# Backward sums of the first 448 segments inside flow's loop, and a node network padded to 128 x 128

## The edit

The edges are split at segment 448 (448 x 512 = 229,376 edges). The first 64 partitions of the tally count the early edges, the others the late ones, and `block_tables` makes two tables instead of one. `backward_rows` has an early and a late part, with zero rows behind each. `flow` runs its first pairs of steps as before; then `jump_ahead` moves the ranks to the late part, SyncE waits until the early rows are sent, and from the next pair on each step also loads, compares, multiplies and adds one chunk of 1024 early rows. An odd number of early chunks gets one more empty chunk, so that the split falls between pairs. `backward_sums` reads the late part alone. The tally starts after the eighth turn of the first convolution, on indices loaded there. In `node_mlp` both weights are padded with zeros to 128 rows, the hidden weight to 128 columns too (the bias row makes the row of ones), and the sums stand in the 128-row `YHF`.

```diff
+SQ = 7
+EARLY_ROWS = 64
+EARLY_SEGS = SQ * EARLY_ROWS
+EA1 = EARLY_SEGS * CH
+EB = E - EA1
...
+def shared_turns(engine, loops, step, last=None, between=None):
+    pairs = 1 + engine.snap(engine.value_load(loops[0:1, 11:12], min_val=MIN_PAIRS - 1, max_val=MAX_PAIRS - 1))
+    shared = engine.snap(engine.value_load(loops[0:1, 9:10], min_val=MIN_SHARED, max_val=MAX_SHARED))
+    for u in range(2):
+        step(0, u, None)
+    with engine.Fori(1, pairs) as i:
+        for u in range(2):
+            step(i, u, None)
+    if between is not None:
+        between()
+    for u in range(2):
+        step(pairs, u, None)
+    for u in range(2):
+        step(pairs + 1, u, 0)
...
+    with engine.Fori(1, shared) as c:
+        for u in range(2):
+            step(pair(c), u, c)
...
 # flow, SyncE
+            def load_sums(c, u):
+                off = sp.value_load(crow_off[0:1, bass.ds(2 * c + u, 1)], min_val=0, max_val=EA1)
+                if started(c):
+                    sp.wait_ge(csum_done[u], c)
+                    plain(sp, go)
+                sp.dma_start(crows[u].rearrange("p t w -> p (t w)"),
+                             bwd_dram[bass.ds(off, CHS), :].rearrange("(p t) w -> p (t w)", t=TS)).then_inc(cloaded[u], 16)
...
 # flow, VectorE, in keys(i, u, c): between the one-hot of the step and the wait for its ranks
+                if c is not None:
+                    if started(c) or u:
+                        k, v = before(c, u)
+                        add_sums(k, v, before(i, u)[0])
+                    dve.wait_ge(clo_ready[u], c + 1)
+                    if started(c):
+                        dve.wait_ge(csum_done[u], c)
+                    nc.vector.tensor_tensor(chot[u], cols_p[:, P:2 * P].unsqueeze(1).to_broadcast([P, TS, P]),
+                                            clo[u][:, :].unsqueeze(2).to_broadcast([P, TS, P]), ALU.is_equal).then_inc(chot_ready[u], 1)
...
 # flow, TensorE, in hidden(i, u, c): ahead of the wait for the gathered rows
+            def early_sums(c, u, i):
+                pe.wait_ge(chot_ready[u], c + 1)
+                pe.wait_ge(added[u], 2 * i)
+                for j in range(TS):
+                    last = nc.tensor.matmul(sum_p[u][0:FW, P:2 * P], crows[u][:, j, 0:FW], chot[u][:, j, :], start=(j == 0), stop=(j == TS - 1))
+                last.then_inc(csum_done[u], 1)
...
+                if c is not None:
+                    early_sums(c, u, i)
                 pe.wait_ge(gathered[u], (i + 1) * 16 * T)
...
 # node_mlp
-                    nc.tensor.matmul(hid_p[g % HIDS][0:H, 0:n * P], wh[:, :], F[:, b * P:(b + n) * P],
+                    nc.tensor.matmul(hid_p[g % HIDS][:, 0:n * P], wh[:, :], F[:, b * P:(b + n) * P],
...
-                                                wt["wn2"][:, 0:C], start=True, stop=True)
+                                                wn2_h[:, :], start=True, stop=True)
```

More of the change, by code:

```diff
@@ L145, in build @@
         less_first = sb("less_first", [P, NCT])
-        off_s, blk_s, less_first_s = sb("off_s", [1, NCS], I32), sb("blk_s", [1, NCS], I32), sb("less_first_s", [P, NCS])
+        spare_z = NB1 * 2 * H
+        off_s, blk_s = (Z[0:1, spare_z + n * 2 * NCS:spare_z + (n + 1) * 2 * NCS].bitcast(I32) for n in range(2))
+        less_first_s = Z[:, spare_z + 4 * NCS:spare_z + 6 * NCS]
+        shared_at = spare_z + 6 * NCS
+        shared_rows = [Z[:, shared_at + u * TS * BW:shared_at + (u + 1) * TS * BW].rearrange("p (t w) -> p t w", t=TS) for u in range(2)]
+        shared_at += 2 * TS * BW
+        shared_hot = [Z[:, shared_at + u * CHS:shared_at + (u + 1) * CHS].rearrange("p (t w) -> p t w", t=TS) for u in range(2)]
+        shared_at += 2 * CHS
+        jump = Z[:, shared_at:shared_at + NB1]
         first = [sb(f"first{k}", [P, NB1]) for k in range(2)]
-        loops = sb("loops", [P, 8], I32)
+        loops = sb("loops", [P, 12], I32)
         flags = sb("flags", [P, 1], I32)
@@ L505, in block_tables @@
         sem = Semaphores(nc, own, tag)
[L506 to L512, removed]
+        tot, first, num, nch, upto, cfirst, obase = (sb1(n, [P, 2, NB1]) for n in (
+            "tot", "first", "num", "nch", "upto", "cfirst", "obase"))
+        zero = sb1("zero", [P, NB1])
+        num_i, num_j, turn_i = sb1("num_i", [P, 2, NB1], I32), sb1("num_j", [P, 2, NB1], I32), sb1("turn_i", [P, 1], I32)
+        cid = sb1("cid", [P, CQ])
+        blk, off, less_first = (sb1(n, [P, 2, CQ]) for n in ("blk", "off", "less_first"))
+        cmp = sb1("cmp", [P, 2, CQ, NB1])
+        blk_i, off_i = sb1("blk_i", [P, 2, CQ], I32), sb1("off_i", [P, 2, CQ], I32)
+        total_p, late_p, turned_p, joined_p = (own.enter_context(nc.psum_tensor(f"{tag}_{n}", [P, 512], FP32))
+                                               for n in ("total_p", "late_p", "turned_p", "joined_p"))
         wf2_t = sb1("wf2_t", [H, H + 1])
@@ L541, in _ @@
[L541 to L552, removed]
@@ L559, in _ @@
-            link(nc.vector.tensor_scalar(off_i[:, :], off[:, :], float(E), None, ALU.min))
-            nc.vector.tensor_copy(blk_i[:, :], blk[:, :]).then_inc(tables, 1)
+            link(nc.vector.tensor_copy(tot[:, 0, :], total_p[:, 0:NB1]))
+            link(nc.vector.tensor_copy(tot[:, 1, :], late_p[:, 0:NB1]))
+            link(nc.vector.tensor_copy(first[:, :, 1:NB1], tot[:, :, 0:NB]))
+            link(nc.vector.tensor_tensor(num[:, :, :], tot[:, :, :], first[:, :, :], ALU.subtract))
+            link(nc.vector.tensor_scalar(num_i[:, :, :], num[:, :, :], float(ch - 1), None, ALU.add))
@@ new lines, in _ @@
+            link(nc.vector.tensor_scalar(num_j[:, :, :], num_i[:, :, :], ch.bit_length() - 1, None, ALU.arith_shift_right))
+            link(nc.vector.tensor_copy(nch[:, :, :], num_j[:, :, :]))
+            for s in range(2):
+                link(nc.vector.tensor_tensor_scan(upto[:, s, :], nch[:, s, :], zero[:, :], 0.0, ALU.add, ALU.add))
+            put_turns(link, nc, loops, 4, upto[:, 1, NB1 - 1:NB1], turn_i)
+            link(nc.vector.tensor_copy(begin[:, :], first[:, 0, :]))
+            link(nc.vector.scalar_tensor_tensor(jump[:, :], first[:, 1, :], float(BASE_B), tot[:, 0, :], ALU.add, ALU.subtract))
@@ new lines, in _ @@
+            link(nc.vector.tensor_copy(cfirst[:, :, 1:NB1], upto[:, :, 0:NB]))
+            link(nc.vector.scalar_tensor_tensor(obase[:, :, :], cfirst[:, :, :], -float(ch), first[:, :, :], ALU.mult, ALU.add))
+            ids = cid[:, :].unsqueeze(1).to_broadcast([P, 2, CQ])
+            for s in range(2):
+                link(nc.vector.tensor_tensor(cmp[:, s, :, 0:NB], cid[:, :].unsqueeze(2).to_broadcast([P, CQ, NB]),
+                                             upto[:, s, 0:NB].unsqueeze(1).to_broadcast([P, CQ, NB]), ALU.is_ge))
@@ new lines, in _ @@
+            link(nc.vector.tensor_reduce(blk[:, :, :], cmp[:, :, :, 0:NB], AX.X, ALU.add))
+            link(nc.vector.tensor_scalar(less_first[:, :, :], blk[:, :, :], -float(P), None, ALU.mult))
+            for s in range(2):
+                link(nc.vector.tensor_tensor(cmp[:, s, :, :], col[:, 0:NB1].unsqueeze(1).to_broadcast([P, CQ, NB1]),
+                                             blk[:, s, :].unsqueeze(2).to_broadcast([P, CQ, NB1]), ALU.is_equal))
+                link(nc.vector.tensor_tensor(cmp[:, s, :, :], cmp[:, s, :, :],
+                                             obase[:, s, :].unsqueeze(1).to_broadcast([P, CQ, NB1]), ALU.mult))
@@ new lines, in _ @@
+            link(nc.vector.tensor_reduce(off[:, :, :], cmp[:, :, :, :], AX.X, ALU.add))
+            link(nc.vector.scalar_tensor_tensor(off[:, :, :], ids, float(ch), off[:, :, :], ALU.mult, ALU.add))
+            link(nc.vector.tensor_scalar(off_i[:, 0, :], off[:, 0, :], float(EA1), None, ALU.min))
+            link(nc.vector.tensor_scalar(off_i[:, 1, :], off[:, 1, :], float(BASE_B), float(E + CHS), ALU.add, ALU.min))
+            nc.vector.tensor_copy(blk_i[:, :, :], blk[:, :, :]).then_inc(tables, 1)
@@ L950, in exponent @@
                 nc.scalar.activation(lo[u][:, :], dsti[u][:, :], ACT.Identity, bias=less_first[:, bass.ds(BUFS * i + u, 1)]).then_inc(lo_ready[u], 1)
-                if tally is not None and u == 0:
-                    src_f, junk, thr, diff = tally
-                    if started(i):
-                        act.wait_ge(tallied, i)
-                    nc.scalar.activation(junk, src_f, ACT.Sign, bias=thr[:, bass.ds(i, 1)], scale=-1.0,
-                                         accum_out=diff[:, bass.ds(i, 1)]).then_inc(tallied, 1)
+                if t is not None and u == 0:
+                    if started(t):
+                        act.wait_ge(tallied, t)
+                    nc.scalar.activation(junk, src_f, ACT.Sign, bias=thr[:, bass.ds(t, 1)], scale=-1.0,
+                                         accum_out=diff[:, bass.ds(t, 1)]).then_inc(tallied, 1)
                 act.wait_ge(logw_ready[u], i + 1)
                 nc.scalar.activation(wgt[u], logw[u][:, :, :], ACT.Exp).then_inc(w_ready[u], 1)
```

(67 more changed lines are left out.)

177 lines of the change are left out of this document (110 added, 67 removed).

## What the kernel has to compute

```python
past, future = src, dst
x_p, x_f = x[past], x[future]
flow_fwd = concatenate([x_f, x_p, edge_attr], axis=1)
flow_bwd = concatenate([x_p, x_f, edge_attr], axis=1)
flow_processed = mlp(concatenate([flow_fwd, flow_bwd]), Wf1, bf1, Wf2, bf2)
flow_total = segment_sum(flow_processed, concatenate([future, past]), n)
x = layernorm(x + mlp(flow_total, Wn1, bn1, Wn2, bn2))
```

## Baseline

| profile of the kernel before | |
|---|---|
| the profiled execution's own time | 17301.81 us |
| its span in the trace | 17299.9 us |
| TensorE matmul busy | 10469.3 us (61%), x47159 |
| TensorE weight load busy | 7882.5 us (46%) |
| VectorE busy | 8600.6 us (50%), x25221 |
| ScalarE busy | 3262.1 us (19%) |
| GpSimd busy | 12067.7 us (70%), x12770 |
| DMA | 627.58 MB, mean 36 GB/s |

### Its profile

How to read it: one execution, slowest core, us unless ns; L and a number is a source line. 1 busy time by engine, 2 the same in 40 slices (tenths; PEclk the granted TensorE clock), 3 DMA queues, 4 the chain that set the end, 5 groups by cost and what they waited for, 6 DMA issues and landing times. The chain is left out here.

```text
span 17299.9 us, 268904 instructions
## 1 busy us (share of the span) xinstructions
PE 10469.3 (61%) x47159; PEld 7882.5 (46%) x47159; DVE 8600.6 (50%) x25221; ACT 3262.1 (19%) x9988; POOL 12067.7 (70%) x12770
## 2 busy tenths in 40 slices
PE   4555555554455454545666666666666666666699
PEld 3444444444444444444344444444444444444498
DVE  5555555556555555555434333343433434434386
ACT  2222222222000000001122222222222222222211
POOL 6777777774777777775477777777777777777700
PEclk6666666666555555555688878788888888888798
DMA  2111111112111111111111111111111111111254
GB/s 41 16 16 16 16 15 15 15 15 72 15 15 15 15 15 15 15 15 11 38 43 43 43 43 43 43 43 43 43 43 43 43 43 43 43 43 43 43 154 120
DMA packets 1851894, 627.58 MB, mean 36 GB/s; under 512 B 1594120, under 2 KB 1694648, under 8 KB 1851066
## 3 DMA queue, kind: packets, MB, share of 16 engines
q0 software_dynamic: 401952, 415.22, 10.8%
q1 hardware_dynamic: 1448152, 211.95, 7.9%
q10 hardware_dynamic: 1762, 0.12, 0.0%
HBM read 510.07 MB, written 149.53 MB: 38 GB/s over the span
## 5 line engine op out<-in xcount | busy, mean ns | idle before, releaser
L969 PE MATMUL conv_agg<-conv_wx,conv_hot 128*128 128x193 f32 (+1 forms) x12544 | 3972.2, 492 | 3945.8 <-DVE conv_wx L909 3945.8
L969 PEld LDWEIGHTS conv_agg<-conv_wx,conv_hot 128*128 128x128 f32 x12544 | 3292.0, 309 | 4625.7 <-DVE conv_wx L909 3487.9
L1319 POOL DMA_INDIRECT backward_rows<-flow_bwd,flow_idx x3136 | 3081.3, 983 | 958.1 <-issue 955.6
L877 POOL DMA_INDIRECT conv_rows<-h_rows,conv_srci x3136 | 2961.8, 944 | 1046.8 <-issue 915.4
L1330 POOL DMA_INDIRECT flow_qp<-qp_rows,flow_srci x3136 | 3002.7, 958 | 962.7 <-issue 821.9
L877 POOL DMA_INDIRECT conv_rows<-in_x,conv_srci x3136 | 2965.4, 946 | 992.7 <-issue 939.1
L1485 PE MATMUL flow_hid_p<-flow_qp,ident 128*128 128x512 f32 x1568 | 1181.5, 844 | 1803.9 <-DMA flow_qp<-qp_rows,flow_srci 1801.5
L901 DVE TENSOR_TENSOR Z<-Z,conv_agg 64x193 f32 (+1 forms) x1568 | 518.7, 331 | 2813.4 <-PE conv_agg L969 2807.8
L909 DVE TENSOR_TENSOR conv_wx<-conv_rows,conv_wgt_p 128x768 f32<-128x768 f32 (+1 forms) x1568 | 1391.8, 888 | 495.1 <-DMA conv_rows<-h_rows,conv_srci 365.4
L1432 ACT ACTIVATE flow_hot_t<-flow_hot_p 128x512 f32<-128x512 f32 x784 | 468.2, 597 | 6053.1 <-PE flow_hot_p L1470 6053.1
L1461 PE MATMUL flow_sum_p<-flow_hot,flow_fwd 128*65 128x128 f32 x6272 | 1048.7, 321 | 826.9 <-ACT flow_fwd L1418 826.9
(11 more groups left out here) (281 smaller groups left out, 13401.1 us busy)
## 6 DMA issues: line engine op xcount, KB each, us to landing
bwd_rows<-backward_rows SPq DMA_DIRECT2D x436, 264.0 KB
conv_rows<-in_x,conv_srci POOLq DMA_INDIRECT x3136, 2.4
conv_rows<-h_rows,conv_srci POOLq DMA_INDIRECT x3136, 2.4
flow_qp<-qp_rows,flow_srci POOLq DMA_INDIRECT x3136
backward_rows<-flow_bwd,flow_idx POOLq DMA_INDIRECT x3136, 2.3
conv_srci<-edges_src SPq DMA_DIRECT2D x1568, 2.0 KB
conv_dsti<-edges_dst SPq DMA_DIRECT2D x1568, 2.0 KB
conv_ea<-edges_ea SPq DMA_DIRECT2D x1568, 6.0 KB
```

What stands on the lines that cost most here:

```text
L877: pool.indirect_dma_start(out=rows[u][:, j, :], out_offset=None, in_=table[:, :], in_offset=bass.IndirectOffsetOnAxis(ap=srci[u][:, j:j + ...
L969: last = nc.tensor.matmul(agg[u][:, 0:W], hot[u][:, j, :], wx[u][:, j, :], start=(j == 0), stop=(j == T - 1))
L1319: pool.indirect_dma_start(out=bwd_dram[:, :], out_offset=bass.IndirectOffsetOnAxis(ap=idx[u][:, j:j + 1].bitcast(U32), axis=0), in_=bwd[u] ...
```

## A guess before measuring

The prediction took TensorE to bound the backward sums and GpSimd flow's steps. It summed 17291 - 383 (sums) + 25 (slow steps) - 40 (network) + 8 (tables, setup) = 16,901 us, range 16,840 to 16,990.

## Timing with the edit

The edit saved 2.6% of the run time.

The kernel after takes 16847.12 us (median of 4 runs, 16838.19 to 16860.62), beside 17291.71 us for the kernel before on the same chip: the ratio is 0.9742, with a 95% interval of 0.973 to 0.9754. It is 444.6 us faster. The profiled execution took 16838.54 us, with a span of 16836.8 us.

A forecast was written before the change was run, and what follows sets the result against it.

The forecast's parts named there:

- That flow is bound by GpSimd, and that the new work stands right before waits: Flow's loop: eight GpSimd transfers fill a 10.2 us step; TensorE waits 2.4 us, VectorE 2.8, so most added work hides.
- 25 us for steps at a low clock: Flow's last 334 or so steps: some slow steps leave TensorE no idle time, adding 25 us.
- clock of 0.86: Flow before the change: TensorE's granted clock, read from the profile, leaving some slow steps without idle time.
- 0.08 us a step: Flow's steps with early sums: allowance for slow steps in which TensorE has no idle time, 25 us altogether.
- 216 late chunks at 1.74 us, 377 us: Backward sums after flow: 167 chunks plus about 49, half a chunk for each of 98 blocks.
- saving of 383 us: Backward sums after flow: 436 chunks, about 760 us, fall to 216 chunks, 377 us.
- 40 us from the padded network: Node network: if padding restores the clock from 0.51, about 90 us of matmul halve; likeliest gain 40 us.
- 8 us for tables and setup: Doubled tables and setup: they add about 8 us.
- The strongest way to end slower: Flow: TensorE at half clock becomes the bound, 15.1 us a step, near 18,500 us total; chance of slower overall 0.04.

## Review

### Why the prediction was right, and where it missed

The kernel got faster by 444.6 us where 390 us were forecast, and the median of 16847.12 us lies close to the lower end of the range (16,840): two of the four executions, at 16838.19 and 16838.54, are just below it. The main cause is that the backward sums that TensorE did alone behind flow shrank from 436 chunks to 196, 419.9 us less in the trace, while the 334 chunks that moved into flow cost it next to nothing: with them left out altogether, flow lasted 8003.2 us instead of 8004.8. Before the change it was 8009.2.

- **That flow is bound by GpSimd, and that the new work stands right before waits.** Right. The step stayed at 10.2 us, eight transfers of 0.96 to 0.98 us with 0.30 us between them. VectorE's wait for the ranks went from 2.8 us a step to nothing, and 0.9 us of it came back at its next wait, for earlier sends, so the comparison of 1.21 us and the small work around it used 1.8 us of idle time. The matmuls took a part of TensorE's wait for gathered rows, which went from 2.4 to 1.4 us a step. With the early matmuls issued twice the step still did not grow (backward sums 0.4 us later), so TensorE is not the limit there.
- **25 us for steps at a low clock.** Missed. The forecast took the clock of 0.86 as given and expected some slow steps in which the matmuls would show. The trace of the kernel before has such steps: from 12,013 to 12,023 us the clock was 0.50 with TensorE busy 8.39 of 9.39 us, and the final hidden matmul behind found its rows there, as in three of 39 steps. But the 0.08 us a step was the author's estimate, and no run shows it: flow with the sums was 1.6 us longer than without them. The clock did not stay: over the window that holds all the early sums (12,800 to 16,420 us) it was 0.83 before the change and with the sums left out, 0.95 with them, and 0.99 with their matmuls doubled. All 5344 new matmul records took 272 or 273 ns, as in the windows at 1.00, so none of them ran in a slow step. TensorE's older matmuls got shorter (the final hidden one 677 ns on average, 813 with the sums left out), and about 582 us of new matmul (334 chunks at 1.74 us) added only 227 us of busy time. In these runs more busy time in this window went with a higher clock: 2423, 2650 and 3118 us with 0.83, 0.95 and 0.99.
- **216 late chunks at 1.74 us, 377 us.** These are the rows of the edges behind segment 448, which are still summed after flow. The chunk's price was right (196 chunks in 345.2 us are 1.76 us each), the count was not. The forecast added half a chunk for each of 98 blocks. But a block holds 170,624 / 98 = 1741 late rows on average, and that needs two chunks of 1024, so the trace's 196 are exactly two for each block. Before, the 436 chunks were 4.45 for each block of 400,000 / 98 = 4082 rows, so the half chunk did fit there. The saving of 383 us was 37 us too small, nearly all of it the 20 chunks too many. The split itself costs chunks by the same rounding: about three for each block in the early part and two in the late one are some 490 in place of 436, and it pays only because the early ones ride along in flow.
- **40 us from the padded network.** Right in size in the profiled execution (43.0 us), and the padding is needed for it: with the old network put back the kernel took 16881.18 us, 34 us more than with the padded one by medians, and the network took 105.1 us again, at a clock of 0.50 but for its start. About 90 us of matmul did halve: from the end of the backward sums to the end of the span TensorE's records were busy 89.36 us before (from 17,196 us, mean clock 0.53) and 44.06 us after (from 16,776 us, 0.90 in the mean and 1.00 up to the last matmul). What the forecast did not see is that padding need not bring the whole gain. With the padding alone on the kernel before, the gain was 24.6 us and the clock fell part-way through the network, which took 82.8 and 80.9 us in two traces; with the late matmuls doubled in the kernel after it took 82.5. In the traces part of the network's gain thus goes with the shorter sums ahead of it; as the forecast had no such condition, that its 40 us came out is in part luck. What decides in a single execution stays open.
- **8 us for tables and setup.** Start to flow's first gather grew by 4.2 us, but among traces of kernels that are equal up to there it differs by more (8424.8 to 8430.6 us with the change, 8416.1 and 8429.8 us with the padding alone), so the size of this term isn't shown.

In the trace the span fell by 463.1 us, 73 more than forecast: 37 from the chunk count, 29 from flow (4.4 us shorter instead of 25 longer), 4 from the setup and 3 from the network; of flow's part only the 25 us that did not appear is shown, as 4.4 us is within what traces differ by. All four errors went the same way, so none hid another. The timed medians differ by less than the spans, 444.6 us, since the profiled execution before lies 10.1 us above its median, and the one after 8.6 us below, where two of the four took 16855.7 and 16860.62 us.

The strongest way to end slower named in the forecast was that TensorE would sit at half clock and become flow's bound. The opposite happened: with the added matmuls the clock was 0.95 in place of 0.83.

### What to carry to other kernels

When a loop is bound by one engine's issue (here GpSimd, in which eight transfers with their gaps fill the step), work that a later stage does alone on other engines can ride along, if each piece is put right ahead of a wait that its engine has anyway; the sum of those waits per step is a first estimate of the room, and doubling the added work shows how much of it is left. Here the estimate was too low: TensorE waited 2.4 us a step, and the doubled matmuls, 3.5 us a step at 1.74 us for a chunk, still fitted, as the clock rose from 0.83 to 0.99. Count chunks from the rows per group and round up for each group, rather than adding half a chunk on average: 1741 rows are two chunks of 1024 for every group. And ask what the added work does to the clock before pricing a shared step at the one of before: in this loop more work for TensorE shortened the work that was already there (677 ns in place of 813 for the final hidden matmul).

### What the runs showed of the hardware that was not expected

In the kernel after with the unpadded network put back, TensorE's records filled whole windows of 10 us of that network, and yet the granted clock there was 0.50. With the weights padded to 128 rows, and the hidden one to 128 columns, windows of 8.85 to 10.00 us busy had 1.00 in the kernel after. Part of the fuller windows is the low clock itself: the second layer's matmul records took 401 ns there (median) and 276 ns in the padded network. So the clock of this network did not go with its records' busy time, while flow's did: here 10.00 of 10 us went with 0.50 and 8.85 with 1.00. No run pads one part alone, so which part of the padding matters is not shown. Of the 64 added columns of the hidden weight only the one for the row of ones is zeros: the other 63 repeat the first 63 hidden columns, and the zero rows of the second weight drop them. Whether their being non-zero matters is not shown either.

The same padded network did not keep its clock in every trace. Behind 765 us of unbroken full-clock matmuls (the kernel before with the padding alone, two traces) and behind 687 us (the kernel after with the late matmuls doubled, one trace) it kept 1.00 for about 20 us and then fell to 0.50. Behind 345 us (the kernel after, and the same with the early sums left out or their matmuls doubled) it kept 1.00 to the end of its matmuls in all three traces (none of the second layer's records took over 297 ns). That the longer stretch causes the fall is suggested by these six traces and not proven: timed executions without a trace differ by 17 to 26 us within one kernel.

The bulk loads of early rows, 264 KB each and 334 of them, raised the DMA engines' share in flow from 0.18 to 0.30 without a change in GpSimd's transfer means (0.982 and 0.957 us with them, 0.982 and 0.956 without).
